# Key and query stacks laid out by stride: slot rows on every sixth partition instead of in blocks of 16

### Which function is being tuned?

```
q = (layernorm(x) @ Wq)   # heads 32, size 16
k = (ctx @ Wk); v = (ctx @ Wv)   # 8 groups, size 16, repeated 4 times
scores = einsum('bhqd,bhkd->bhqk', q, k) * 16 ** -0.5
out = softmax(scores) @ v
x = x + out @ Wo
...
```

### Which lines change?

Slot s takes the rows s, s + 6, s + 12, ... up to 96 in both stacks, instead of the rows 16 s to 16 s + 15. It is made at the three places that fill the stacks; sources, sizes and the number of transfers are as they were, and so are the matmuls that read the stacks.

```
             for s in range(SLOTS):
                 if Q_PART[s] == part:
-                    eng.dma_start(qstack[HD * s:HD * s + HD].rearrange("p g b n -> p g (b n)"),
+                    eng.dma_start(qstack[s:STACK:SLOTS].rearrange("p g b n -> p g (b n)"),
                                   qparts[:, part, 0:BPT].rearrange("p b r t -> p (b r t)")).then_inc(first_queries, 16)
...
                 for s in range(SLOTS):
                     if K_PART[s] == part:
-                        sp.dma_start(kstack[HD * s:HD * s + HD, m % 4], kparts[:, m % 2, part]).then_inc(kstack_loaded[m % 4], 16)
+                        sp.dma_start(kstack[s:STACK:SLOTS, m % 4], kparts[:, m % 2, part]).then_inc(kstack_loaded[m % 4], 16)
...
                 for s in range(SLOTS):
-                    sp.dma_start(qstack[HD * s:HD * s + HD, :, m % 4],
+                    sp.dma_start(qstack[s:STACK:SLOTS, :, m % 4],
                                  qparts[:, Q_PART[s], 4 * trip + m].rearrange("p r t -> p (r t)")).then_inc(qstack_loaded[m % 4], 16)
```

### What does the profiler show before the change?

How to read it: one execution, slowest core, us unless ns; L and a number is a source line. 1 busy time by engine, 2 the same in 40 slices (tenths; PEclk the granted TensorE clock), 3 DMA queues, 4 the chain that set the end, 5 groups by cost and what they waited for, 6 DMA issues and landing times.

```text
span 326.5 us, 7969 instructions
## 1 busy us (share of the span) xinstructions
PE 306.0 (94%) x2762; PEld 225.6 (69%) x2762; DVE 222.6 (68%) x391; ACT 187.0 (57%) x370; POOL 112.2 (34%) x201
## 2 busy tenths in 40 slices
PE   7888998699999999999999997999999998999996
PEld 2576984477777777777777775766658667866664
DVE  3573789658778778778778776575765189767552
ACT  4441337557776876876876875659666322345220
POOL 1410315732341341351341351316610616561320
PEclk9995999979999999999999998899999999999999
DMA  7989926984987988988988999859100000000002
GB/s 207 395 146 206 192 31 171 161 147 105 166 201 157 144 195 165 146 201 162 140 199 168 133 198 188 206 140 168 72 3 2 2 7 7 9 6 6 4 32 96
DMA packets 38619, 41.50 MB, mean 127 GB/s; under 512 B 19088, under 2 KB 33424, under 8 KB 36368
## 3 DMA queue, kind: packets, MB, share of 16 engines
q1 hardware_dynamic: 38160, 40.80, 60.5%
q10 hardware_dynamic: 432, 0.33, 0.9%
HBM read 24.07 MB, written 1.05 MB: 77 GB/s over the span
## 4 chain that ended last, share of the span: by engine, by line
PE 73%; DMA 9%; DVE 8%; ACT 3%; POOL 2%; issue 2%; SPq 1%; ACTq 0%; DVEq 0%; POOLq 0%
PE b_d L1020 9%; PE b_c L1094 8%; DMA kstack<-kparts 5%; PE b_s L1058 5%; DMA cx<-in_ctx_dram 4%; PE b_v L995 4%; PE b_k L995 4%; PE b_v L997 4%; PE b_v L996 4%; PE b_k L996 4%; PE b_k L997 4%; PE b_x L1058 3%; PE b_c L1043 3%; DVE negmax L798 2%; PE b_t L1029 2%
## 5 line engine op out<-in xcount | busy, mean ns | idle before, releaser
L602 ACT ACTIVATE region<-b_c 128x512 f32<-128x512 f32 x128 | 74.7, 598 | 39.7 <-PE b_d L1020 19.6
L798 DVE TENSOR_REDUCE negmax<-b_s 128x1 f32<-128x512 f32 x72 | 49.7, 690 | 51.7 <-PE b_s L1058 50.4
L1094 PEld LDWEIGHTS b_c<-qstack,kstack 108*128 108x128 bf16 x512 | 32.7, 99 | 26.8 <-ACT region L602 13.2
L1094 PE MATMUL b_c<-qstack,kstack 108*128 108x128 bf16 x512 | 50.7, 222 | 0.0
L816 DVE TENSOR_TENSOR cT_l<-cx,cT_h 128x512 fp32r<-128x512 f32 x56 | 42.4, 756 | 3.5 <-ACT cT_h L622 3.4
L995 PE MATMUL b_k<-cT_h,wkv_h 128*128 128x512 f32 x64 | 37.2, 581 | 6.7 <-DVE cT_l L848 5.2
L622 ACT ACTIVATE cT_h<-cx 128x512 fp32r<-128x512 f32 x56 | 35.2, 628 | 7.4 <-DMA cx<-in_ctx_dram 7.4
L484 POOL TENSOR_TENSOR mwide<-negmax,zeros 128x4 bf16<-128x4 f32 x32 | 6.8, 213 | 93.9 <-DVE negmax L798 93.9
L798 DVE TENSOR_REDUCE negmax<-b_x 128x1 f32<-128x512 f32 x56 | 38.2, 682 | 0.8 <-PE b_x L1058 0.8
L995 PE MATMUL b_v<-cT_h,wkv_h 128*128 128x512 f32 x64 | 36.1, 564 | 0.4 <-POOL wkv_l L565 0.4
L1058 PE MATMUL b_s<-kstack,qstack 96*128 96x512 bf16 x72 | 28.1, 390 | 7.0 <-DMA kstack<-kparts 5.1
(11 more groups left out here) (359 smaller groups left out, 595.9 us busy)
## 6 DMA issues: line engine op xcount, KB each, us to landing
cx<-in_ctx_dram SPq DMA_DIRECT2D x15, 1024.0 KB, 5.7
kstack<-kparts SPq DMA_DIRECT2D x96, 128.0 KB, 5.2
qstack<-region SPq DMA_DIRECT2D x72, 32.0 KB, 3.4
cx<-in_ctx_dram SPq DMA_DIRECT2D x4, 256.0 KB, 4.6
region<-in_L_xattn_Wq_dram SPq DMA_DIRECT2D x1, 1024.0 KB, 9.0
cx<-in_L_xattn_Wo_dram SPq DMA_DIRECT2D x1, 1024.0 KB, 8.3
cx<-in_L_attn_Wq_dram SPq DMA_DIRECT2D x1, 1024.0 KB, 6.2
region<-in_L_attn_Wo_dram SPq DMA_DIRECT2D x1, 1024.0 KB, 7.7
```

What stands on the lines that cost most here:

```text
L602: nc.scalar.activation(pT[:, g], b_c[g % 2][:].rearrange("p (a n) -> p a n", a=KT), ACT.Exp, scale=SCALE).then_inc(exp_ready, 1)
L798: nc.vector.tensor_reduce(negmax[:, n % 2, g:g + 1], score_bank(n, g, trip)[:], AX, ALU.max, negate=True).then_inc(max_ready, 1)
L1094: last = nc.tensor.matmul(b_c[g % 2][:, P * a:P * a + P], kstack[0:ROWS, m % 4, g, P * a:P * a + P], qstack[0:ROWS, g, m % 4], start=True, ...
```

### How fast was the old version?

| | |
|---|---|
| median of 3 runs | 330.54 us (329.25 to 332.89) |
| profiled execution: its own time, its span | 328.32 us, 326.5 us |
| TensorE matmul busy | 306.0 us, 94% of the span |
| VectorE, ScalarE, GpSimd busy | 68%, 57%, 34% |
| granted TensorE clock, mean | 0.977 |
| queue of SyncE: packets, MB | 38160, 40.80 |
| DMA on the chain that ended last | 9% of the span, of it 5% `kstack` and 4% `cx` |

### What did the forecast say?

The prediction took TensorE to bound the stage, so only its waits for a stack could shrink. About 4 us of waits and 1.5 us of clock made 5.5 us, from 330.5 to 325 us, range 320.5 to 331 us.

### Faster or slower?

Change in run time: -3.0%.

The changed kernel took 320.15 us in the median of four runs (319.36 to 321.73), beside 329.89 us for the kernel before: a ratio of 0.9698 with a 95% interval of 0.962 to 0.9776. Ratios and their intervals are of the fast runs alone and need not be the quotients of the medians beside them: on the third chip 320.75 and 325.81 us have the quotient 0.984. The profiled execution took 320.47 us, its span is 318.7 us: 7.8 us less than the 326.5 us of the profiled execution before.

The account below looks back on a forecast made before the run.

Parts of the forecast that it names:

- nothing shows in the steady loop: From 100 to 150 us TensorE is busy without a gap, so nothing a transfer does can show in the time.
- the landing place makes the transfers slow, not the cost of each packet: Key transfers: 128 KB into 16 partitions need 5.2 us, 1,024 KB over all partitions 5.7 us, so place slows them.
- about 4 of the 5.1 us of waits will go: TensorE's key-stack waits, 2.75 us ahead of 64.60 us and 2.38 us ahead of 202.70 us, lose about 4 us.
- the clock gives back about 1.5 us: Behind the two key-stack waits, perhaps 1.5 us of the 1.75 and 0.8 us of lost work come back.
- the sum: Shorter waits and recovered clock together give 5.5 us, from 330.5 to 325 us.
- each wait drops the clock: Clock at 0.95 for 35 us after the first key-stack wait, 0.92 for 10 us around the second.
- The feared way to no gain: Six transfers queue behind 1,024 KB loads, held by each packet's cost; waits stay, 330.5 us; within 1% had chance 0.32.

Follow-up runs that it names:

- the third chip: Session with the unchanged changed kernel beside the kernel before, and two other layouts: 320.75 us against 325.81 us, ratio 0.9787 (0.967 to 0.9904).

### Why was the prediction right in its direction and too small?

The main cause of the outcome: in blocks of 16 neighbouring rows the key transfers were too slow, so TensorE, which is full in the steady loop of the pipeline, stood waiting for a key stack at two slots (slot n scores batch n, in eight groups of heads, and its first score matmul waits for the six transfers of that batch's keys). With the rows strided, a packet of 1,024 bytes takes 65 ns instead of 119 (medians), a key transfer lands in 3.8 us instead of 5.2, and the waits on the key stack fall from 5.1 us to none in the two profiled executions; with them went 3.0 us that a lower clock cost behind the waits. Striding the key rows alone brought most of the gain (ratios of 0.986 and 0.985 in two sessions); striding the query rows alone brought none (0.9998, 0.9944 to 1.0051).

- That nothing shows in the steady loop: right for the profiled pair, not in general. The DMA engines' busy share fell from 88% to 59% from 100 to 150 us, and the lead of the changed kernel stood at 3.9 us from the middle of slot 2 to slot 12. But a second trace of the kernel before, on another chip, waited 0.66 us at slot 6 and 0.49 us at slot 12 for a key stack. The loop was near such waits: from slot 4 to slot 12 the last key transfer landed 0.1 to 1.3 us before its matmul in the first trace before, and 2.6 to 4.0 us before it in the changed kernel.
- That the landing place makes the transfers slow, not the cost of each packet: right. The packets keep their sizes and number, and those that land in the stacks became faster, while the context's packets of 8,192 bytes stayed at 311 and 309 ns. With both stacks on every second of 32 rows the packets of the keys took 78 ns, so spreading over 96 partitions isn't needed for most of the effect. The Trainium skill's page "SBUF — State Buffer", section "Door 1: The DMA port swizzle", has four neighbouring partitions share one port; the order of the three packet times agrees with it, but no trace here shows a port, and that packets stand in line for one is argued, not shown.
- That about 4 of the 5.1 us of waits will go: a term too small. Both waits went whole, 2.62 and 2.50 us between the same matmuls.
- That the clock gives back about 1.5 us: the term of the sum that failed most. It gave 1.55 + 1.44 = 2.99 us. The prediction had read 1.75 + 0.8 = 2.55 us of lost work and let only 1.5 us of it come back, without a reason; all of it came back, and more. The second fall had moreover been read from a stretch that ended at 204 us, 1.3 us after TensorE resumed, while the low clock went on behind it; the work from 202.70 to 211.00 us took 8.30 us before and 6.85 after. Waits, clock and 0.25 us of a later opening make 2.62 + 2.50 + 2.99 - 0.25 = 7.86 us, and the spans differ by 7.84.
- That each wait drops the clock: not so as a rule. The clock fell behind both waits of the first trace before, but in other runs not behind waits of up to 2.86 us.
- The sum was then taken from the median of before, but the waits from its profiled execution, and with 328.32 us that was shorter than each of the four timed runs (328.59 to 332.89 us). The medians differ by 9.7 us, the profiled executions by 7.85. How the longer executions lost their extra time was not traced. The second trace of the kernel before had waits on the key stack at four slots instead of two, and on that chip 2.2 of the 7.55 us between the spans of the two kernels lay ahead of the middle of slot 0. Whether the layout shortens the opening is not shown: the fifth group of slot 0 started at 41.7 to 44.2 us in three traces with both stacks in blocks and at 41.4 to 42.4 us in three of the changed kernel. So the predicted 325 us was 4.9 us too long, and 320.15 us lies 0.35 us below the range.
- The feared way to no gain, that the transfers stay held behind the 1,024 KB loads, did not come, but it wasn't empty: the layout with every second row, whose packets were nearly as fast, still waited 2.9 and 2.7 us at slot 13 in two executions, where constants, context and query transfers are in the queue with the keys. Why that layout waits there and the changed one doesn't is open. Open too is whether the query rows carry a part: with both stacks strided the kernel took 320.75 us, with the keys alone 322.47 us on the same chip, and the intervals overlap; the one trace of each had 0.9 and 2.5 us of waits on the key stack.

### What carries over to other kernels?

A transfer within SBUF that lands in a few neighbouring partitions can be slow for its place alone, as the 119 and 65 ns a packet of this case: compare its time with that of a larger load that spreads over all partitions, and if the row order is free, stride it. When an engine is full in the loop, look for the few slots where a transfer ends its wait, and price each one as the wait and the low clock behind it, taken from the same piece of work on both sides of the wait's end rather than from a window of fixed length. Before taking a profiled execution's waits as typical, see where that execution stands among the timed runs.

### What did the runs show that was not expected?

- Query packets of 256 bytes went from 30.8 to 18.9 ns in the mean when only the key rows were strided, and stayed at 29.5 ns when only their own were (medians of 21, 18 and 19 ns): here the slow landing of one kind of transfer was paid in part by its neighbours in the queue.
- The clock's fall does not follow from the length of the wait. It fell behind waits of 2.75, 2.38 and 1.95 us at slots 2 and 13, and not behind waits of 1.85, 1.36, 2.86 and 2.68 us at the same slots, nor behind one of 2.07 us at slot 14; the half slot behind slots 2 and 13 took 8.3 to 8.4 us where it fell and 6.9 us where it didn't. What decides it is open.
- The kernel before is less steady from chip to chip: its medians lie between 325.8 and 329.9 us over the four sessions, beside 319.9 to 320.75 us for the changed kernel in three. From run to run both vary: the kernel before from 325.2 to 334.4 us in ten runs of one session, the changed one from 318.5 to 326.8 us in four runs on the same chip.
